# Attention scores of a causal block: the masked part selected by GpSimd after the exponential, products with V two steps behind

## The chip, the core and the metric

One core of one Trainium2 chip. The time is that of the whole program on the device, in microseconds, the median of several runs.

## The reference

A block of three parts over 4 sequences of 1024 tokens of 256 values, with 16 heads of 16 values in the attention and 8 experts (the two best for each token) in the layers around it:

```python
x = x + 0.5 * ffn(layernorm(x))
x = x + attention(layernorm(x))
x = x + 0.5 * ffn(layernorm(x))

# attention
scores = einsum('bhqd,bhkd->bhqk', q, k) / sqrt(16)
scores = scores + where(tril(ones((S, S))) == 0, -1e9, 0)
out = einsum('bhqk,bhkd->bhqd', softmax(scores), v)
```

The change touches the attention between the scores and the product with V, and the order of GpSimd's work beside it.

## The kernel before

Everything is one program on one core; each engine's instructions stand in an order written out by hand, and semaphores join them. First the routing and the experts of the first layer run, then the attention, then routing and experts of the second.

The attention goes batch by batch (`NB` = 4), in each by groups of four heads (`NG` = 4), in each by 12 pieces (`PIECES`, L46): a piece is one tile of 128 keys against up to 512 queries. Half 0 of the queries has pieces 0 to 3, half 1 has pieces 4 to 11. Pieces 0 to 3 and 8 to 11 hold a part of the diagonal (`DIAG`) and have 512, 384, 256 and 128 columns a head; 4 to 7 are full. One piece of one group is a *step*: 48 a batch, 192 in all. Within a step the four heads are taken in units that fill one bank (`EXP_UNITS`, L50): four units of one head, for 256 columns two of two heads, for 128 one of four. A group has 38 units.

For a unit TensorE makes the scores in one of two banks (`score_pe`, L1055); q and k are stacked in bf16 parts, and three more rows subtract the row maximum. On a diagonal piece a second product (L1073) adds a large negative mask to the 128 columns of each head on the diagonal. ScalarE takes the exponential (`exp_act`, L1076) into the ring `PR`, which has room for two steps. Then `value_pe` (L1091) multiplies with V (with a column of ones beside each head's 16 values, for the sum), into one bank for four heads. It stands on TensorE in the step after its own, behind the unit that holds head 1.

The row maxima come from a separate pass, one group ahead: TensorE makes the scores again (`max_pe`, L989, with its own mask product L1002), and VectorE reduces them (`max_dve`, L1013). These pieces are spread over the steps; VectorE then turns and splits the maxima and a DMA puts them in the stacked rows, which the first scores of a group wait for.

Beside that, steps carry work of other batches (`LAST_JOBS`, `NEXT_JOBS`, L1157): the output projection and the routing of the batch before, the projections of q, k and v of the batch after. A job is on TensorE in its step, on ScalarE and VectorE one step later. The rotation of q and k (`rotate_pool`, L828) follows on GpSimd two steps later, the low part (`part3_pool`, L857) six. The ranks of the routing are a job of step 44 (L1158); so VectorE makes the slots (`slot_dve`, L390) in its step 45, and GpSimd (`groups_pool`, L1311) scatters 16 tiles of rows by them at step 46 (`route_pool`, L433) and waits for their landing at step 47. `slot_dve` ends with the routing weights (L429). V is written by `v_dve` (L867) into `VN` and copied to `V` at step 0 of its batch (`v_copy_dve`, L876).

Of the kernel before, what the change touches and what calls it, by code (L numbers as in the profile page):

```python
# [6 lines left out]
F32 = mybir.dt.float32  # L7
# [44 lines left out]
EXP_N = EXP_BEFORE[NP_]  # L52

# [73 lines left out]
def build(nc, x, wq, bq, wk, bk, wv, bv, wo, bo, router_w, w1, w2, fbias, consts, rope, out):  # L127
    ctx = ExitStack()
    with ctx:
# [46 lines left out]
        LGT = sb("LGT", [NE, SEQ], F32)  # L176
# [53 lines left out]
        QB = sb("QB", [P, 2, C], F32)  # L230
        QS = sb("QS", [P, 3, C], F32)
# [12 lines left out]
        def gate(eng, sem_, value):  # L244
# [16 lines left out]
        at = sems("att", "rope_in const qkv qb swap cos sin rot p1 low p2 p3 parts_out0 parts_out1 parts_out2 v_ps vn v stk_in00 stk_in01 stk_in10 stk_in11 "  # L261
                         "mx_ps mx_red m_link m_done m3_link m3 m_out m_row st exp pv ot b7 b7_free a_link biased")
# [170 lines left out]
        def route_pool(pool, s, b, xn=XN, slt=SLT, choices=range(TOPK)):  # L433

            gate(pool, s["route"], 1 + b)
            for c in choices:
                for t in range(TPB):
# [296 lines left out]
        def start_pool(pool, b):  # L734

            pool.wait_ge(ln["r1"]["xn"], TPB * (b + 1))
            for t in range(0, TPB, 2):
                rows = X[:, bass.ds(b * TPB + t, 2), :]
                ins = nc.gpsimd.tensor_tensor(rows, rows, FB[:, :].unsqueeze(1).to_broadcast([P, 2, D]), ALU.add)
            ins.then_inc(ff[1]["biased"], 1)  # L740
# [126 lines left out]
        def v_dve(dve, b, i, bk):  # L867
            dve.wait_ge(at["v_ps"], 4 * b + i + 1)
            for t in range(2):
                ins = nc.vector.tensor_tensor(  # L870
                    VN[:, 2 * i + t, 0:HEADS * VW].rearrange("p (h d) -> p h d", d=VW)[:, :, 0:HD],
# [3 lines left out]

        def v_copy_dve(dve, b, prev):  # L876

            dve.wait_ge(at["vn"], 4 * b + 4)
            if prev:
                dve.wait_ge(at["pv"], 2 + STEPS * b)  # L880
            nc.vector.tensor_copy(V[:, :, :], VN[:, :, :]).then_inc(at["v"], 1)
# [173 lines left out]
        def score_pe(pe, b, step, k):  # L1055
# [11 lines left out]
            for i, h in enumerate(heads):  # L1067
                ins = nc.tensor.matmul(o[:, i, :], STK[g % 2][0:ROWS, h, j * P:j * P + P],  # L1068
                                       STQ[g % 2][0:ROWS, h, q0:q0 + cols], start=(i == 0),
                                       stop=not DIAG[p] and i == len(heads) - 1, skip_group_check=True)  # L1070
# [577 lines left out]
```

## Time and profile before

| | |
|---|---|
| median of 3 runs | 1713.35 us (1711.44 to 1715.68) |
| the profiled execution | 1717.73 us, span 1715.9 us |
| TensorE busy | 1491.2 us (87%) |
| VectorE busy | 1092.1 us (64%) |
| ScalarE busy | 759.4 us (44%) |
| GpSimd busy | 728.6 us (42%) |
| mean granted clock of TensorE | 0.926 |

The span is that from the first to the last instruction of the profiled execution. An engine's busy time is that of its instructions laid together; a product counts from its start to its modelled end, so that products that follow closely overlap. Tenths of busy time stand for each of 40 slices of the span, some 43 us each.

### The profile page before, as it was taken

How to read it: one execution, taken by the hardware profiler on the slowest of the kernel's cores; microseconds unless marked ns; L12 is line 12 of the kernel's file. 1: busy time of each engine (PE TensorE's matmuls, PEld its weight loads, DVE VectorE, ACT ScalarE, POOL GpSimd, SP SyncE). 2: the span in 40 equal slices, each digit the busy share in tenths (PEclk: the TensorE clock that was granted, in tenths of full speed). 3: DMA queues.
4: the chain of work that ended last, by engine and by line, in shares of the span. 5: the costliest groups of instructions: out<-in, count | busy, mean ns of one | idle time of the engine just before them, and what ended most of it. 6: DMA issues, size and time to landing. Idle time of an engine off the chain costs nothing. (4 is left out here: it accounts for less than half of the span.)

```text
span 1715.9 us, 27292 instructions
## 1 busy us (share of the span) xinstructions
PE 1491.2 (87%) x9793; PEld 1047.4 (61%) x9793; DVE 1092.1 (64%) x2543; ACT 759.4 (44%) x1537; POOL 728.6 (42%) x629
## 2 busy tenths in 40 slices
PE   3459999999936899999898999899963999999997
PEld 2249999999934345345443554343332899999996
DVE  7755544554438888788977898777635554455553
ACT  2214444334413356665564556555632344443441
POOL 2764755555545014202623135030144275555663
PEclk8679999999967799999998999999985999999999
DMA  9438433444243112210223112131012354334423
GB/s 342 158 114 268 86 71 72 100 99 99 24 136 100 50 39 66 85 54 26 65 85 103 48 49 76 49 115 53 27 49 99 112 111 99 94 93 99 99 50 116
DMA packets 129869, 157.87 MB, mean 92 GB/s; under 512 B 15514, under 2 KB 118523, under 8 KB 129627
## 3 DMA queue, kind: packets, MB, share of 16 engines
q1 hardware_dynamic: 103192, 120.94, 22.1%
q0 software_dynamic: 24192, 33.77, 10.2%
q8 instruction: 79, 1.29, 0.3%
q10 hardware_dynamic: 2352, 1.42, 0.3%
q14 instruction: 54, 0.44, 0.1%
HBM read 92.45 MB, written 68.87 MB: 94 GB/s over the span
## 5 line engine op out<-in xcount | busy, mean ns | idle before, releaser
L1084 ACT ACTIVATE PR<-bank 128x512 f32<-128x512 f32 (+1 forms) x608 | 329.2, 574 | 222.7 <-PE bank L1073 132.9
L1013 DVE TENSOR_REDUCE MX<-bank 128x1 f32<-128x512 f32 (+3 forms) x608 | 367.1, 655 | 88.8 <-PE bank L998 46.8
L613 DVE CAST HH<-GE 128x512 fp32r<-128x512 f32 x256 | 116.6, 456 | 330.5 <-ACT GE L568 328.5
L568 ACT ACTIVATE GE<-bank 128x512 f32<-128x512 f32 x256 | 153.8, 601 | 339.4 <-PE bank L517 337.5
L701 POOL DMA_INDIRECT token_sum<-YS,GOAL x120 | 206.0, 1717 | 224.5 <-ACT YS L588 186.1
L530 PE MATMUL bank<-W2H,HH 128*128 128x256 f32 x1024 | 289.7, 283 | 1.2 <-DVE HL L615 1.2
L530 PE MATMUL bank<-W2L,HH 128*128 128x256 f32 x1024 | 290.0, 283 | 0.0
L530 PE MATMUL bank<-W2H,HL 128*128 128x256 f32 x1024 | 289.0, 282 | 0.0
L998 PE MATMUL bank<-STK,STQ 96*128 96x512 bf16 (+3 forms) x768 | 231.6, 346 | 36.8 <-DVE MX L1013 25.9
L1068 PE MATMUL bank<-STQ,STK 99*128 99x512 bf16 (+3 forms) x768 | 230.2, 340 | 19.4 <-ACT PR L1084 8.8
L530 PEld LDWEIGHTS bank<-W2H,HH 128*128 128x128 f32 x1024 | 193.4, 189 | 10.1 <-DVE HL L615 1.6
L530 PEld LDWEIGHTS bank<-W2H,HL 128*128 128x128 f32 x1024 | 193.0, 188 | 8.0
L438 POOL DMA_INDIRECT expert_rows<-XN,SLT x112 | 116.7, 1042 | 188.6 <-DVE XN L429 156.1
L998 PEld LDWEIGHTS bank<-STK,STQ 96*128 96x128 bf16 x768 | 69.2, 100 | 206.6 <-DVE MX L1013 120.3
L530 PEld LDWEIGHTS bank<-W2L,HH 128*128 128x128 f32 x1024 | 192.9, 188 | 0.0
L615 DVE TENSOR_TENSOR HL<-GE,HH 128x512 fp32r<-128x512 f32 x256 | 184.2, 720 | 8.8
L1100 PE MATMUL bank<-PR,V 128*32 128x512 f32 (+3 forms) x1536 | 171.2, 519 | 0.2 <-ACT PR L1084 0.2
L517 PE MATMUL bank<-XEH,W1H 128*128 128x512 f32 x512 | 164.3, 402 | 2.8 <-DVE XEL L493 2.8
L517 PE MATMUL bank<-XEL,W1H 128*128 128x512 f32 x512 | 161.2, 396 | 0.0
L517 PE MATMUL bank<-XEH,W1L 128*128 128x512 f32 x512 | 160.8, 395 | 0.0
L1068 PEld LDWEIGHTS bank<-STQ,STK 99*128 99x128 bf16 x768 | 70.4, 99 | 106.5 <-ACT PR L1084 51.8
L637 POOL TENSOR_TENSOR W2L<-WRAW,W2H 128x256 fp32r<-128x256 f32 x112 | 105.5, 942 | 57.0 <-ACT W2H L550 56.9
(147 smaller groups left out, 2192.2 us busy)
## 6 DMA issues: line engine op xcount, KB each, us to landing
WRAW<-in_L_ffn_w_dram SPq DMA_DIRECT2D x32, 1024.0 KB, 8.6
XR<-expert_rows SPq DMA_DIRECT2D x32, 518.0 KB, 5.0
qk_parts<-PT SPq DMA_DIRECT2D x32, 384.0 KB, 2.7
STQ<-qk_parts SPq DMA_DIRECT2D x192, 64.0 KB, 2.3
STK<-qk_parts SPq DMA_DIRECT2D x180, 64.0 KB, 2.2
expert_rows<-ZERO SPq DMA_DIRECT2D x16, 518.0 KB, 13.4
token_sum<-X SPq DMA_DIRECT2D x8, 1024.0 KB, 9.1
X<-in_L_attn_x_dram SPq DMA_DIRECT2D x4, 1024.0 KB, 13.5
```

What stands on the lines that cost most here:

```text
L438: nc.gpsimd.indirect_dma_start(out=xe[:, :], out_offset=bass.IndirectOffsetOnAxis(ap=slt[:, c * TPB + t:c * TPB + t + 1], axis=0), in_=xn[ ...
L517: ins = nc.tensor.matmul(UP[f % 4][:, :], w[:, d, cols], a[k][:, d, :], start=(i == 0), stop=(i == len(ops) - 1))
L530: ins = nc.tensor.matmul(o, h[:, f % 4, rows], w[:, f, :], start=(f == 0 and t % 2 == 0 and i == 0), stop=(f == NF - 1 and i == 2), skip_g ...
L568: nc.scalar.activation(GE[:, f % 2, :], UP[f % 4][:, :], ACT.Gelu_apprx_tanh).then_inc(s["gelu"], 1)
L613: nc.vector.tensor_copy(HH[:, f % 4, :], GE[:, f % 2, :]).then_inc(s["h_hi"], 1)
L615: nc.vector.tensor_tensor(HL[:, f % 4, :], GE[:, f % 2, :], HH[:, f % 4, :].bitcast(F32), ALU.subtract).then_inc(s["h_lo"], 1)
L701: nc.gpsimd.indirect_dma_start(out=acc[ph][:, :], out_offset=bass.IndirectOffsetOnAxis(ap=GOAL[:, k, t:t + 1], axis=0), in_=YS[k][:, t, :] ...
L998: ins = nc.tensor.matmul(o[:, k, :], STQ[g % 2][0:STACK, h, q * P:q * P + P], STK[g % 2][0:STACK, h, c * C:c * C + cols], start=(k == 0), ...
L1013: nc.vector.tensor_reduce(rows, o, AX.X, ALU.max).then_inc(at["mx_red"], 1)
L1068: ins = nc.tensor.matmul(o[:, i, :], STK[g % 2][0:ROWS, h, j * P:j * P + P], STQ[g % 2][0:ROWS, h, q0:q0 + cols], start=(i == 0), stop=not ...
L1084: nc.scalar.activation(PR[:, first:first + len(heads), 0:cols], STB[n % 2][:, 0:len(heads) * cols].rearrange("p (h n) -> p h n", n=cols), ...
L1100: ins = nc.tensor.matmul(PVB[32 * h:32 * h + 32, off:C], V[:, j, (g * GH + h) * VW:(g * GH + h) * VW + 32], PR[:, (step * GH + h) % (2 * G ...
```

## The change

- The mask product of the scores (L1073) is gone. Instead GpSimd goes over the exponentials of a diagonal piece, four heads by 128 columns, and keeps those whose query isn't before the key; the rest becomes 0 (`keep_pool`). It stands at the head of the next step in GpSimd's order and waits for all exponentials of its own step. There are 128 such selections.
- The products with V stand two steps behind the scores, and those of a diagonal piece wait for the selection. The ring `PR` has room for three steps. Copies of finished outputs on ScalarE stand one step later.
- V has two buffers that `v_dve` writes directly; the copy is gone. To make room the routing logits (`LGT`) lie in `QB`.
- The bias additions on GpSimd are cut in four parts, one a step.
- The scatters of routed rows are spread: in batches 1 and 2 eight of them at steps 44 to 47, two a step, for the batch before, the other eight at steps 0 to 3 of the next batch; the wait for their landing is at step 8. In the last batch all sixteen stand behind the last selection.

The mask product of the separate maximum pass stays.

```diff
+KEEP_N = sum(DIAG)
+def keep_count(step):
+    return step // NP_ * KEEP_N + sum(DIAG[:step % NP_])
...
-        PR = sb("PR", [P, 2 * GH, C], F32)
-        V = sb("V", [P, TPB, HEADS * VW + VPAD], F32)
-        VN = sb("VN", [P, TPB, HEADS * VW + VPAD], F32)
+        PR = sb("PR", [P, 3 * GH, C], F32)
+        VS = [sb(f"V{i}", [P, TPB, HEADS * VW + VPAD], F32) for i in range(2)]
...
-            if DIAG[p]:
-                ident16 = ID16[:, :].unsqueeze(1).to_broadcast([P, len(heads), P])
-                ins = nc.tensor.matmul(o[:, :, 0:P], MASK16[:, :], ident16, start=False, stop=True, skip_group_check=True)
             ins.then_inc(at["st"], 1)
+
+        def keep_pool(pool, b, step):
+
+            if not DIAG[step % NP_]:
+                return
+            pool.wait_ge(at["exp"], 2 + EXP_BATCH * b + exp_count(step + 1))
+            rows = PR[:, step % 3 * GH:step % 3 * GH + GH, 0:P]
+            nc.gpsimd.affine_select(rows, rows, [[0, GH], [1, P]], ALU.is_ge, 0.0, base=0,
+                                    channel_multiplier=-1).then_inc(at["keep"], 1)
...
-            act.wait_ge(at["pv"], STEPS * b + step + 1)
+            act.wait_ge(at["pv"], STEPS * b + step)
...
-                    for u in outputs(b, step, 1, prev):
+                    for u in outputs(b, step, 2, prev):
...
-            pe.wait_ge(at["exp"], 2 + EXP_BATCH * b + exp_count(step + 1))
+            if DIAG[p]:
+                pe.wait_ge(at["keep"], KEEP_N * NG * b + keep_count(step + 1))
+            else:
+                pe.wait_ge(at["exp"], 2 + EXP_BATCH * b + exp_count(step + 1))
...
-                        if step:
-                            value_pe(pe, b, step - 1)
+                        if step > 1:
+                            value_pe(pe, b, step - 2)
                         elif prev:
-                            value_pe(pe, b - 1, STEPS - 1)
+                            value_pe(pe, b - 1, STEPS - 2 + step)
...
-                    if h == 1 and step == 0:
-                        v_copy_dve(dve, b, prev)
...
             for step in range(STEPS):
+                if step:
+                    keep_pool(pool, b, step - 1)
+                elif prev:
+                    keep_pool(pool, b - 1, STEPS - 1)
...
-                if pre and step == 14:
-                    bias_pool(pool, b + 1)
+                if pre and step in range(14, 18):
+                    bias_pool(pool, b + 1, [step - 14])
                 if prev and step == 22:
                     norm_pool(pool, ln["r1"], b - 1)
-                if prev and step == 28:
-                    start_pool(pool, b - 1)
-                if prev and step == 46:
-                    route_pool(pool, rt[1], b - 1)
-                if prev and step == STEPS - 1:
-                    for c in range(TOPK):
-                        pool.wait_ge(rt[1][f"scattered{c}"], SCATTERED * b)
-                    pool.sem_inc(rt[1]["sent"], 1)
+                if prev and step in range(28, 32):
+                    start_pool(pool, b - 1, [step - 28])
+                if prev and pre and step in range(44, 48):
+                    route_pool(pool, rt[1], b - 1, choices=[0], tiles=range(2 * step - 88, 2 * step - 86))
+                if b >= 2 and step in range(4):
+                    route_pool(pool, rt[1], b - 2, choices=[1], tiles=range(2 * step, 2 * step + 2))
+                if b >= 2 and step == 8:
+                    sent_pool(pool, b - 1)
...
-            value_pe(pe, NB - 1, STEPS - 1)
+            for n in (2, 1):
+                value_pe(pe, NB - 1, STEPS - n)
...
             batches(groups_pool, pool)
+            keep_pool(pool, NB - 1, STEPS - 1)
+            route_pool(pool, rt[1], NB - 2)
+            sent_pool(pool, NB - 1)
             norm_pool(pool, ln["r1"], NB - 1)
```

## Rows read from the trace of the kernel before

**Rows 1.** The page's first line.
```profile
span 1715.9 us, 27292 instructions
```

**Rows 2.** Windows: stretch, length, busy us (count) of PE, PEld, DVE, ACT, POOL; clock; DMA.
```profile
566.70:1262.30 695.60, 639.26 (x4519) 297.73 (x4518) 547.71 (x1227) 400.56 (x760) 175.06 (x132) 0.95 0.20 60
...
766.90:782.41 15.51, 15.51 (x134) 10.26 (x131) 10.96 (x24) 6.45 (x13) 0.00 (x0) 1.00 0.25 70
782.41:797.00 14.59, 12.33 (x100) 6.05 (x99) 13.95 (x39) 7.30 (x14) 6.44 (x3) 1.00 0.14 39
...
1158.61:1169.76 11.15, 10.44 (x88) 4.72 (x87) 7.18 (x12) 6.31 (x12) 0.00 (x0) 1.00 0.19 52
...
741.88:753.02 11.14, 10.43 (x87) 4.71 (x87) 8.43 (x14) 6.31 (x12) 0.00 (x0) 1.00 0.21 61
```

**Rows 3.** Lines by form: instruction, count, busy us, mean ns, idle before.
```profile
L1073 PE MATMUL bank<-ID,MASK 128*128 128x128 bf16 x256 | 58.3, 228 | 0.0
...
L881 DVE COPY V<-VN 128x2296 f32<-128x2296 f32 x4 | 5.4, 1346 | 0.0
```

**Rows 4.** Timeline of TensorE, one mask product: start, us, instruction.
```profile
1163.73 0.22 PE L1073 MATMUL bank<-ID,MASK 128*128 128x128 bf16 x1
1163.79 0.38 PE L998 MATMUL bank<-STK,STQ 96*128 96x512 bf16 x1
```

**Rows 5.** Line L1100, idle time before it, by what ended it (us, times).
```profile
  ACT PR L1084: 8.4, 31
```

**Rows 6.** Lines by form, GpSimd's memsets.
```profile
L1601 POOL MEMSET VN<- 128x2296 f32 x1 | 2.0, 2012 | 2.3 <-DMA token_sum<-YS,GOAL 2.3
L1604 POOL MEMSET MX<- 128x256 f32 x1 | 0.4, 358 | 0.0
```

**Rows 7.** Timelines where one batch ends, GpSimd and TensorE, for batches 1 and 2.
```profile
925.13 1.15 POOL L438 DMA_INDIRECT expert_rows<-XN,SLT  x1 [36.71 <-DVE XN L429]
...
921.99 0.85 PE L1100 MATMUL bank<-PR,V 128*32 128x384 f32 x8
...
947.54 1.06 PE L1100 MATMUL bank<-PR,V 128*32 128x512 f32 x8
...
1112.87 1.17 POOL L438 DMA_INDIRECT expert_rows<-XN,SLT  x1 [37.14 <-DVE XN L429]
...
1115.63 0.97 POOL L438 DMA_INDIRECT expert_rows<-XN,SLT  x1 [0.30 <-issue]
...
1133.54 1.06 PE L1100 MATMUL bank<-PR,V 128*32 128x512 f32 x8
```

**Rows 8.** Timelines of steps 32 to 34 of batch 0, ScalarE, GpSimd, TensorE.
```profile
696.91 1.15 ACT L1084 ACTIVATE PR<-bank 128x512 f32<-128x512 f32 x2 [0.83 <-PE bank L1073]
...
699.00 1.84 ACT L1084 ACTIVATE PR<-bank 128x384 f32<-128x384 f32 x4
...
696.60 1.78 POOL L834 TENSOR_TENSOR QC<-QB,ROPE 128x512 f32<-128x512 f32 x1 [3.73 <-DVE QS L818]
698.46 1.28 POOL L837 TENSOR_TENSOR QC<-QC,QS 128x512 f32<-128x512 f32 x1
699.69 1.16 POOL L859 TENSOR_TENSOR PT<-QS,PT 128x512 bf16<-128x512 f32 x1
...
703.38 0.64 PE L1100 MATMUL bank<-PR,V 128*32 128x256 f32 x8
```

**Rows 9.** Timeline of VectorE, the same eight instructions beside GpSimd and alone.
```profile
836.30 3.58 DVE L295 TENSOR_SCALAR XN<-X,MV,RSTD 128x256 f32<-128x256 f32 x8
...
1285.40 2.67 DVE L295 TENSOR_SCALAR XN<-X,MV,RSTD 128x256 f32<-128x256 f32 x8
```

**Rows 10.** Timelines of the last steps, ScalarE, TensorE, GpSimd.
```profile
1260.63 1.10 ACT L1084 ACTIVATE PR<-bank 128x512 f32<-128x512 f32 x2 [0.56 <-PE bank L1073]
...
1261.87 0.43 PE L1100 MATMUL bank<-PR,V 128*32 128x128 f32 x8
...
1261.15 1.10 POOL L438 DMA_INDIRECT expert_rows<-XN,SLT  x1 [54.72 <-DVE XN L429]
```

More of the change, by code:

```diff
@@ L431, in slot_dve, with route_pool @@
             assert k.n == SLOT_LINKS, k.n
-        def route_pool(pool, s, b, xn=XN, slt=SLT, choices=range(TOPK)):
+        def route_pool(pool, s, b, xn=XN, slt=SLT, choices=range(TOPK), tiles=range(TPB)):
             gate(pool, s["route"], 1 + b)
             for c in choices:
-                for t in range(TPB):
+                for t in tiles:
                     nc.gpsimd.indirect_dma_start(
@@ L732, in start_dve, with start_pool @@
             nc.vector.tensor_tensor(rows, rows, FB[:, :].unsqueeze(1).to_broadcast([P, NS, D]), ALU.add).then_inc(ff[0]["biased"], 1)
-        def start_pool(pool, b):
+        def start_pool(pool, b, parts=range(4)):
             pool.wait_ge(ln["r1"]["xn"], TPB * (b + 1))
-            for t in range(0, TPB, 2):
-                rows = X[:, bass.ds(b * TPB + t, 2), :]
+            for i in parts:
+                rows = X[:, b * TPB + 2 * i:b * TPB + 2 * i + 2, :]
                 ins = nc.gpsimd.tensor_tensor(rows, rows, FB[:, :].unsqueeze(1).to_broadcast([P, 2, D]), ALU.add)
-            ins.then_inc(ff[1]["biased"], 1)
+                if i == 3:
+                    ins.then_inc(ff[1]["biased"], 1)
         def start_sync(sp, ph, b):
@@ L868, in v_dve @@
             dve.wait_ge(at["v_ps"], 4 * b + i + 1)
+            if i == 0 and b == 1:
+                dve.wait_ge(at["const"], 6)
+            if i == 0 and b > 1:
+                dve.wait_ge(at["pv"], 2 + STEPS * (b - 1))
             for t in range(2):
                 ins = nc.vector.tensor_tensor(
[L871 removed]
+                    VS[b % 2][:, 2 * i + t, 0:HEADS * VW].rearrange("p (h d) -> p h d", d=VW)[:, :, 0:HD],
                     bk[:, t * D:(t + 1) * D].rearrange("p (h d) -> p h d", d=HD),
@@ L1082, in exp_act @@
                 act.wait_ge(at["st"], EXP_BATCH * b + n + 1)
-                first = step % 2 * GH + heads[0]
+                first = step % 3 * GH + heads[0]
                 nc.scalar.activation(PR[:, first:first + len(heads), 0:cols],
@@ L1099, in value_pe @@
             for h in range(GH):
-                ins = nc.tensor.matmul(PVB[32 * h:32 * h + 32, off:C], V[:, j, (g * GH + h) * VW:(g * GH + h) * VW + 32],
-                                       PR[:, (step * GH + h) % (2 * GH), 0:cols],
+                ins = nc.tensor.matmul(PVB[32 * h:32 * h + 32, off:C], VS[b % 2][:, j, (g * GH + h) * VW:(g * GH + h) * VW + 32],
+                                       PR[:, step % 3 * GH + h, 0:cols],
                                        start=(j == 0), stop=(j == 4 * c + 3), skip_group_check=True)
@@ L1148, in proj_dve, with bias_pool @@
             nc.vector.tensor_tensor(rows, bk[:, :].rearrange("p (t d) -> p t d", t=2), rows, ALU.add).then_inc(pj["added"], 1)
-        def bias_pool(pool, b):
+        def bias_pool(pool, b, parts=range(4)):
             pool.wait_ge(ln["att"]["xn"], TPB * (b + 1))
-            nc.gpsimd.tensor_tensor(xb(b), xb(b), BO[:, :].unsqueeze(1).to_broadcast([P, TPB, D]), ALU.add).then_inc(at["biased"], 1)
+            for i in parts:
+                rows = X[:, b * TPB + 2 * i:b * TPB + 2 * i + 2, :]
+                ins = nc.gpsimd.tensor_tensor(rows, rows, BO[:, :].unsqueeze(1).to_broadcast([P, 2, D]), ALU.add)
+                if i == 3:
+                    ins.then_inc(at["biased"], 1)
         LAST_JOBS = {4 + i: ("turn_out", i) for i in range(4)} | {8 + i: ("proj", i) for i in range(4)} \
@@ L1617, in _ @@
             bias_pool(pool, 0)
+            nc.gpsimd.memset(VS[1][:, :, :], 0.0).then_inc(at["const"], 1)
+            pool.wait_ge(at["const"], 5)
+            nc.gpsimd.memset(ones(VS[1]), 1.0).then_inc(at["const"], 1)
+            pool.wait_ge(at["const"], 6)
             batches(groups_pool, pool)
+            keep_pool(pool, NB - 1, STEPS - 1)
+            route_pool(pool, rt[1], NB - 2)
+            sent_pool(pool, NB - 1)
             norm_pool(pool, ln["r1"], NB - 1)
```

25 lines of the change are left out of this document (13 added, 12 removed).

## The prediction

> **What bounds the kernel now.** I read the busy slices first, to find the stretch that the change touches, then windows of it, the forms of its instructions, and the order of instructions in single steps. The attention stretch runs from 566.7 to 1262.3 us. TensorE is busy for 639.3 of its 695.6 us and VectorE for 547.7, ScalarE for 400.6 and GpSimd for 175.1 [rows 1, 2]. There are 192 steps (4 batches, 4 groups, 12 pieces), so 3.62 us each. I cut the stretch into quarters of a group (four steps: pieces 0-3, 4-7 or 8-11). In some, TensorE has no gap at all: 15.51 busy of 15.51. In others VectorE is the fuller one: 13.95 of 14.59 against 12.33 for TensorE. Where there is no side work, TensorE shows 10.44 of 11.15, the rest short waits for exponentials [rows 2]. So in most quarters work taken from TensorE's queue should come out of the time.
>
> **What the change removes.** By the code 22 of a group's 38 score units end in a mask product, 352 in all: 256 of 128 columns, 64 of 256, 32 of 512. A busy time of 228 ns for one of 128 [rows 3] counts the depth of the pipeline again, so I take the distance to the next start: a mask starts at 1163.73 and the next product at 1163.79, 0.06 us [rows 4]. The larger ones I take by their columns at 2.4 GHz, 0.11 and 0.21. A quarter with the diagonal has eight, two and one of them: 8 x 0.06 + 2 x 0.11 + 0.21 = 0.91 us, and 32 such quarters make 29.1 us. Columns alone, 65,536 at 2.4 GHz, would be 27.3.
> Not all is on the path. Four quarters (steps 44-47 and the next 0-3, twice) go to a term below. In seven VectorE paces TensorE (steps 12-15 and 20-27 of the two middle batches, and the cold first one): I give these half, 3.2. The other 21 give 19.1. From that I take off 3: at piece 0 TensorE has to wait for exponentials anyway, two of which take 1.15 [rows 8]. Masks: 3.2 + 19.1 - 3 = **-19.3**, bounds 0 and -29.
>
> **Products with V two steps behind** take the wait for the last exponential off TensorE: its wait ahead of L1100 is 8.4 us for 31 of them [rows 5]. I take half: **-4**. Bounds 0 and -8. ScalarE's wait for a free third of the ring is for a product that TensorE's order puts as far ahead as before, so it costs nothing. The copy of V goes, 4 x 1.35 us on VectorE [rows 3]. But steps 0-3 of batch 1, with it, take 11.14 us, against 11.15 for the same pieces without it [rows 2]. I take 0, bound -5. Memsets of a second V buffer (2.0 us [rows 6]) run while GpSimd has nothing to do, and the bias additions, cut in four, are only moved.
>
> **The selection on GpSimd.** No row shows it. It reads one tile of 128x512 and writes it. Memset gives 358 ns for 256 elements and 2012 for 2296, a slope of 0.81 ns, so 0.57 us for 512; a two-input operation of 512 takes 1.16 to 1.78 [rows 6, 8]. I take **0.85 us**, between the first two since there is one input but a comparison, and 0.57 and 1.78 as ends. There are 128: 109 us more on an engine busy for 175 of 696.
> The Trainium skill, "GPSIMD Engine Reference", section 3.1, speaks against elementwise work there: one-input bodies at best 1.8 cycles an element (an estimate of 0.77 us here), two-input ones 2.6 cycles (1.1 us). The two-input row of 1.16 us [rows 8] agrees with it; for a selection no row does. By its 0.77 the sum below would be 1708, at 1.1 us about 1715.
>
> What waits for it? The product of step s runs in step s+2, where before that of s+1 stood. Between the end of the exponentials of step 33 of batch 0 (700.84) and that place (703.38) are 2.54 us, the shortest distance I found inside a batch [rows 8]. 0.85 fits, if GpSimd is free. It is in order, so I went through its queue.
> 1. **Scatter of routed rows.** At step 44 GpSimd now waits for the routing of the last batch, and the selection of step 44 is queued behind that wait. VectorE makes the routing in its step 45, and the first scatter starts at 925.13. TensorE wants the product of step 44 in step 46, at 921.99 [rows 7]. So it stands still for some 6.5 us; part of that it stood before too, a little later, for the row maxima. Then each GpSimd step has two scatters, 2 x (0.97 + 0.30), and a selection with 0.1 between: 3.5 us, for eight steps (44-47, 0-3). The selection of step 3 ends at 925.13 + 8 x 3.5 = 953.1; the product that uses it stands where one of 947.54 stood: 5.7 us late. One batch on: 1112.87 + 28.0 = 1140.9, against 1133.54: 7.4 [rows 7]. TensorE's own queue is full afterwards, so it is not caught up. **+13**; ends +8 with a selection of 0.57, and +28 with 1.78.
> 2. **Rotation queued before the next selection.** Step 33: exponentials of 32 end at 698.06, selection 0.95, rotation 1.78 + 1.28, low part 1.16, selection of 33: 704.2 against 703.38. The other batches come out at 0.1. **+1**, ends 0 and 9.
> 3. **Rotations and low parts themselves come later**, after a selection that waits for exponentials. After the statistics at step 22 the first low part comes some 1.4 us later than VectorE now takes it, in the two middle batches. With smaller ones: **+2**, ends 0 and 8.
> 4. **VectorE beside GpSimd.** Normalizing eight tiles takes 2.67 us in the tail with GpSimd idle, 3.58 while it adds [rows 9]. The selection adds 0.85 us in 3.6 to such overlap: **+2**, ends 0 and 5.
> 5. **Tail.** The last two products wait for two selections: exponentials of step 46 end at about 1261.2, so 1262.2, 1263.1, product 0.43: 1263.6 against 1262.3. The last sixteen scatters start at about 1263.1 instead of 1261.15, and the statistics queued behind them feed the norm [rows 10]. **+2**, ends 1 and 4.
>
> **Sum.** -19.3 - 4 + 13 + 1 + 2 + 2 + 2 = -3.3. The profiled execution took 1717.7 us (span 1715.9), 4.4 above the median of the three runs, 1713.35. Against its own time that is 1714.4; as a median 1713.35 - 3.3, so **1710 us**. The likeliest case's own range is 1702 to 1718.
>
> **Rivals.**
> - *A dear selection makes it slower.* Price per us of selection: 16 steps of term 1, 3 of term 2, 2 of the tail, 21 us. Break-even is at 0.85 + 3.3/21 = 1.0 us, slower by 0.3% from 1.25. At 1.78 it gives 1710 + 20 = **1730**. For it: every two-input row of 512 elements costs 1.16 or more [rows 8]. Against: one input. Chance 0.22.
> - *GpSimd is cheap and the masks count in full.* At 0.57 the 21 steps give 6 back, masks 29 instead of 19.3: **1695**. For it: the gapless quarters. Against: the routing gate, which does not hang on the selection. Chance 0.22.
> - *The change doesn't do what it says on the path.* The masks leave, but exponentials and maxima pace the steps, and only 7 us come out: 1713 - 7 - 2 + 20 = **1724**. For it: VectorE at 13.95 of 14.59. Against: 15.51 of 15.51. Chance 0.13.
> - *The forecast*, 0.43.
>
> **How the numbers follow.** A measurement of this kernel tells about 0.3%, 5 us, from no change: 1708.2 to 1718.5. Of the forecast's 0.43 about 0.17 lies below, 0.25 within, 0.01 above. The cheap case is below (0.22), the dear one mostly above (0.20, 0.02 within), the third above but for 0.03. Faster 0.39, same 0.30, slower 0.31. The range runs from 1695 to 1730.
>
> **What would show it.** Quarters without a gap shrink from 15.51 to about 14.6. The selection's mean is 0.6 to 1.1 us. In step 46 of the middle batches TensorE idles until GpSimd's first two scatters and a selection are over, and eight steps keep a period of 3.5 us. The stretch shortens by about 5 us, and the tail from the last product to the norm grows by 2. Wrong it would be by a selection beyond 1.25 us, by a routing ready before step 44's selection is due, or by diagonal quarters that keep their lengths.

## The result, and the profile after

The changed kernel takes 1720.34 us (median, 1718.47 to 1726.15), the kernel before 1715.68 us (1710.19 to 1720.47) in runs beside it. The ratio is 1.0036 with a 95% interval of 1.0025 to 1.0046: it is slower, by 0.36% or some 6 us. The forecast was 3.3 us faster. The time lies in the range from 1695 to 1730, the sign does not.

First the page of the changed kernel: its first line, then its groups of the selection and of the products with V.

```profile
span 1720.0 us, 26742 instructions
...
L1082 POOL TENSOR_SCALAR_AFFINE_SELECT PR<-PR 128x512 f32<-128x512 f32 x128 | 83.8, 656 | 319.7 <-ACT PR L1093 319.6
...
L1112 PE MATMUL bank<-PR,V 128*32 128x512 f32 (+3 forms) x1536 | 172.4, 523 | 16.3 <-POOL PR L1082 15.5
```

One selection takes 656 ns. Against [rows 1] the span is 4.1 us longer. The products with V now wait 15.5 us for GpSimd. The 8.4 us of [rows 5] are no measure for that: nearly all of them are waits of weight loads (PEld), which run beside other products. Counted by products alone, as on this page, the wait for exponentials before was 0.2 us.

Windows of the changed kernel, with the columns of [rows 2]: the attention stretch; steps 8 to 11 and 12 to 15 of batch 1; then steps 44 to 47 of batch 1 and 0 to 3 of batch 2, where the routed rows are sent.

```profile
569.00:1265.08 696.08, 621.49 (x4160) 278.04 (x4159) 553.05 (x1223) 398.40 (x760) 251.50 (x268) 0.94 0.20 60
766.60:781.63 15.03, 15.03 (x114) 8.55 (x111) 11.14 (x23) 8.27 (x16) 1.94 (x3) 1.00 0.20 57
781.63:796.82 15.19, 13.43 (x97) 6.80 (x94) 14.08 (x38) 6.76 (x14) 5.89 (x8) 0.89 0.19 52
917.13:936.71 19.58, 12.56 (x81) 4.96 (x78) 10.77 (x38) 5.76 (x12) 9.96 (x11) 0.74 0.31 96
936.71:947.97 11.26, 9.71 (x75) 3.78 (x74) 7.87 (x15) 6.17 (x12) 9.54 (x12) 1.00 0.73 226
```

TensorE has 17.8 us less to do in the stretch than before (621.5 against 639.3). Yet from the first score product to the last product with V it takes 696.1 us, where the same marks lay 695.1 us apart before (566.8 and 1261.9). So the expected gain was not lost to work on TensorE: it came back as gaps. One is in the fourth row, 12.56 us busy of 19.58, at a granted clock of 0.74. Steps 44 to 47 took 14.48 us before, counted from their first score product to that of the next four steps. Of the 4.1 us by which the span grew, the stretch has 1.0, what lies ahead of it 2.2 (569.0 against 566.8) and what lies behind it 0.9.

### The profile page after: what moved, and what is told of

The parts are those of the page before. It is cut to its first block and busy times, and to the rows that moved or that the text cites. A ratio compares the mean times of both kernels' runs of the same rounds, so it can differ in the third digit from the quotient of the medians.

```text
span 1720.0 us, 26742 instructions
## 1 busy us (share of the span) xinstructions
PE 1472.3 (86%) x9441; PEld 1027.2 (60%) x9441; DVE 1095.7 (64%) x2539; ACT 756.9 (44%) x1537; POOL 808.0 (47%) x771
## 5 line engine op out<-in xcount | busy, mean ns | idle before, releaser
L1082 POOL TENSOR_SCALAR_AFFINE_SELECT PR<-PR 128x512 f32<-128x512 f32 x128 | 83.8, 656 | 319.7 <-ACT PR L1093 319.6
L1112 PE MATMUL bank<-PR,V 128*32 128x512 f32 (+3 forms) x1536 | 172.4, 523 | 16.3 <-POOL PR L1082 15.5
```

The costliest lines, as they stand in the source:

```text
L1112: ins = nc.tensor.matmul(PVB[32 * h:32 * h + 32, off:C], VS[b % 2][:, j, (g * GH + h) * VW:(g * GH + h) * VW + 32], PR[:, step % 3 * GH + ...
```

## Experiments

All ratios are to the kernel before, run beside each version. Where a text gives microseconds for a difference of ratios, with bounds in brackets, these are taken from the 95% intervals. The traces show one execution of each version.

| kernel | ratio | 95% interval |
|---|---|---|
| changed | 1.0036 | 1.0025 to 1.0046 |
| before_no_mask | 0.9910 | 0.9881 to 0.9940 |
| after_mask_back | 0.9960 | 0.9943 to 0.9977 |
| after_no_select | 0.9873 | 0.9846 to 0.9900 |
| scatter_later | 0.9982 | 0.9965 to 0.9999 |
| select_apart | 0.9954 | 0.9938 to 0.9969 |
| select_twice | 1.0194 | 1.0171 to 1.0218 |
| scatter_later_max7 | 1.0042 | 1.0026 to 1.0059 |
| mask_back_max7 | 1.0028 | 1.0015 to 1.0041 |
| select_first4 | 0.9995 | 0.9980 to 1.0010 |
| select_last4 | 1.0006 | 0.9992 to 1.0019 |
| select_not_8_9 | 0.9959 | 0.9942 to 0.9976 |
| select_first4_later | 0.9954 | 0.9937 to 0.9971 |
| select_where_free | 0.9950 | 0.9932 to 0.9968 |

### What the masks and the order bring

before_no_mask, from the kernel before. It leaves the causal mask of the exponentials out:

```diff
-                                       stop=not DIAG[p] and i == len(heads) - 1, skip_group_check=True)
-            if DIAG[p]:
-                ident16 = ID16[:, :].unsqueeze(1).to_broadcast([P, len(heads), P])
-                ins = nc.tensor.matmul(o[:, :, 0:P], MASK16[:, :], ident16, start=False, stop=True, skip_group_check=True)
+                                       stop=i == len(heads) - 1, skip_group_check=True)
```

> The kernel before without the mask product of the scores (L1073) and nothing in its place: the causal mask is left out of the exponentials, so the time is that of the masks alone. My prediction's step (masks lie on TensorE's path): 19 us less. Theory C (they end in other waits: at each group's first scores the row maxima come by a DMA round trip that starts with a turn at step 9, so what TensorE gains in steps 10 and 11 is lost; in steps 12-15 and 20-28 of the middle batches VectorE paces): 5 to 9 us less.

Its steps 8 to 11 of batch 1 (window):

```profile
763.43:778.02 14.59, 14.59 (x122) 9.53 (x120) 10.89 (x24) 6.40 (x13) 0.00 (x0) 1.00 0.26 74
```

That quarter went from 15.51 [rows 2] to 14.59 us: 0.92, where the working said 0.91. Over the whole kernel the masks bring 0.90%, 15 us (10 to 20): between the two values expected, nearer to 19. In the profiled execution, which at 1693.65 us is the fastest of four with a median of 1700.31, the stretch is 24.7 us shorter (670.86 against 695.60), so the sum is not known to better than those bounds.

after_mask_back, from the changed kernel: no selection, the mask products are there again, and a product with V waits for its exponentials. It is the new order alone (two steps behind, ring of three, two V buffers, GpSimd's other work cut up and spread).

```diff
-                                       stop=i == len(heads) - 1, skip_group_check=True)
+                                       stop=not DIAG[p] and i == len(heads) - 1, skip_group_check=True)
+            if DIAG[p]:
+                ident16 = ID16[:, :].unsqueeze(1).to_broadcast([P, len(heads), P])
+                ins = nc.tensor.matmul(o[:, :, 0:P], MASK16[:, :], ident16, start=False, stop=True, skip_group_check=True)
...
-            if not DIAG[step % NP_]:
-                return
+            return
...
-            if DIAG[p]:
-                pe.wait_ge(at["keep"], KEEP_N * NG * b + keep_count(step + 1))
-            else:
-                pe.wait_ge(at["exp"], 2 + EXP_BATCH * b + exp_count(step + 1))
+            pe.wait_ge(at["exp"], 2 + EXP_BATCH * b + exp_count(step + 1))
```

> The changed kernel with the mask product back on TensorE and no selection: products two steps behind, ring of three, two V buffers, scatters spread. Against the kernel before it is the change of order alone. My prediction: 4 us less. If the second step of distance buys nothing because the scores in front of the product wait for the same exponentials: within 2 us of the kernel before.

0.40% faster, 7 us (4 to 10); the forecast had 4, with 8 as an end.

after_no_select has the last two parts of that diff without the first: no selection and no mask product. The causal part is left out of the exponentials.

> The changed kernel without any selection (the causal part is left out of the exponentials; products with V wait for the exponentials alone), with the scatters where the change put them. If the selections and what is queued around them cost the time: 8 to 12 us below the changed kernel, for the gate of the routing then holds up no product. If the rest of the change (order two steps behind, V in two buffers, GpSimd's work cut up) costs it: within 3 us of the changed kernel.

0.9873, or 21.8 us under the kernel before (17 to 26). The forecast's two gains sum to 23.3. **The gains were sized about right.** Then what selections cost is the distance from here to the changed kernel, 1.63% or 28 us (23 to 33), where the terms 1 to 5 summed to 20 and the expectation had 8 to 12.

### Waiting for the selection, or only having it there

select_apart: GpSimd makes each selection at its place and time, but on another tile, and the products with V wait for exponentials alone.

```diff
-            rows = PR[:, step % 3 * GH:step % 3 * GH + GH, 0:P]
-            nc.gpsimd.affine_select(rows, rows, [[0, GH], [1, P]], ALU.is_ge, 0.0, base=0,
+            if b or step:
+                pool.wait_ge(at["keep"], KEEP_N * NG * b + keep_count(step))
+            nc.gpsimd.affine_select(APART2, APART, [[0, GH], [1, P]], ALU.is_ge, 0.0, base=0,
...
-            if DIAG[p]:
-                pe.wait_ge(at["keep"], KEEP_N * NG * b + keep_count(step + 1))
-            else:
-                pe.wait_ge(at["exp"], 2 + EXP_BATCH * b + exp_count(step + 1))
+            pe.wait_ge(at["exp"], 2 + EXP_BATCH * b + exp_count(step + 1))
```

The wait that is added is GpSimd's for its own selection before; where two selections follow closely the gap between them is 0.18 us with it and without it. The causal part is left out of the exponentials here too.

> The changed kernel with every selection in its place and with its wait, but made on another tile, so that the products with V wait for the exponentials alone (the causal part is left out). It takes away what waits for the selection and leaves what the selection does beside: VectorE slowed by GpSimd's use of the shared interface, rotations and norms queued behind it. The changed kernel stands at 1.0036 of the kernel before, the one without selections at 0.9873. Theory D (waits for selections): most of the 28 us come back, 0.988 to 0.991. Theory E (VectorE beside GpSimd: the split of the row maxima takes 10.0 us instead of 4.2 in its one two-input subtraction, and this chain ends in the first scores of each group): only the routing gate's 10 us come back, 0.996 to 0.999.

It splits the price in halves. Products that wait for selections cost 1.0036 - 0.9954 = 0.82%, 14 us (11 to 17). The mere presence of the selections costs 0.9954 - 0.9873 = 0.81%, also 14 us (9 to 19). The ratio lies just under what theory E had, and far from theory D.

The **second half** is seen in the groups by form of VectorE, in the stretch. First the version without selections (busy, mean ns), then the changed kernel:

```profile
L300 DVE TENSOR_SCALAR XN<-X,MV,RSTD 128x256 f32<-128x256 f32 x48 | 17.9, 444 | 1.1 <-POOL RSTD L308 1.1
L1023 DVE TENSOR_TENSOR MX<-MX 128x16 f32<-128x16 f32 x16 | 5.9, 371 | 0.6
L1054 DVE TENSOR_TENSOR MR<-MR,M 32x128 f32<-32x128 f32 x16 | 4.5, 279 | 0.5
L1050 DVE SCALAR_TENSOR_TENSOR MR<-bank,M 32x128 f32<-32x128 f32 x16 | 4.5, 279 | 0.6
```

```profile
L300 DVE TENSOR_SCALAR XN<-X,MV,RSTD 128x256 f32<-128x256 f32 x48 | 23.1, 551 | 1.1 <-POOL RSTD L308 1.1
L1054 DVE TENSOR_TENSOR MR<-MR,M 32x128 f32<-32x128 f32 x16 | 10.3, 642 | 0.5
L1023 DVE TENSOR_TENSOR MX<-MX 128x16 f32<-128x16 f32 x16 | 6.9, 431 | 0.6
L1050 DVE SCALAR_TENSOR_TENSOR MR<-bank,M 32x128 f32<-32x128 f32 x16 | 4.5, 278 | 0.6
```

The normalisation grows from 17.9 to 23.1 us and the 32x128 subtraction from 279 to 642 ns in the mean. The line below it, an operation of the same size that reads a PSUM bank, does not change. The timelines at step 33 of batch 0 in the changed kernel show how, first VectorE, then GpSimd:

```profile
699.82 0.35 DVE L1052 CAST M<-MR 32x128 bf16<-32x128 f32 x1
700.20 1.14 DVE L1054 TENSOR_TENSOR MR<-MR,M 32x128 f32<-32x128 f32 x1
701.38 0.54 DVE L1056 CAST M<-MR 32x128 bf16<-32x128 f32 x1
```

```profile
700.04 1.16 POOL L865 TENSOR_TENSOR PT<-QS,PT 128x512 bf16<-128x512 f32 x1
701.15 0.69 POOL L1082 TENSOR_SCALAR_AFFINE_SELECT PR<-PR 128x512 f32<-128x512 f32 x1
702.02 0.99 POOL L1082 TENSOR_SCALAR_AFFINE_SELECT PR<-PR 128x512 f32<-128x512 f32 x1 [0.18 <-ACT PR L1093]
```

The subtraction ends at 701.34, after GpSimd's low part has ended at 701.20; the cast that follows it ends at 701.92, after the selection's 701.84. Here a short operation waits out a whole one of GpSimd. What the subtraction waits for is the low part, an addition. Without selections the same addition ran from 698.97 to 700.14, and the subtraction at 700.35 took 0.28 us: the selection and the rotation ahead of it had moved the addition on to the subtraction. So a selection costs in two ways, beside VectorE itself and by shifting other work of GpSimd. The Trainium skill, "SBUF — State Buffer", section "Who interferes with whom", says that a VectorE instruction with two SBUF inputs contends with a GpSimd instruction that reads SBUF. The trace agrees, with 642 against 279 ns for two SBUF operands and 278 against 279 where one operand is in PSUM.

These are small sums on VectorE, which is busy some 13 us more; the table of its forms has 5.8 of them in the subtraction and 5.2 in the normalisation. How do they reach TensorE? One way is a chain: the subtraction makes the row maxima that go out by DMA to the next group's scores, and TensorE waits for them at the group's start. But most of it goes another way. Two of the waits of TensorE in the stretch (what waits, for what: us, times, longest), without selections and then in select_apart:

```profile
PE bank L801 <- DVE V L880: 6.9, 4, 3.4
PE bank L1071 <- DMA STQ<-max_rows: 2.7, 4, 1.4
```

```profile
PE bank L803 <- DVE V L882: 9.4, 4, 4.7
PE bank L1073 <- DMA STQ<-max_rows: 4.0, 4, 2.1
```

All waits of products sum to 8 us more with the selections present (62 against 54). The wait for the maxima's DMA has 1.3 of them. The waits for VectorE in its ordinary work have more: +3.0 for banks of the maximum pass that it has yet to read, +2.8 for the bank of the turned rows, +2.5 at the projections of V, +1.2 for normalised rows. The wait for the transfers of q and k, which stand behind the rotations, went down instead, by 2.5.

By steps, the same two traces differ most here: steps 32 to 35 by +1.3, +1.5 and +1.3 us in batches 0 to 2, steps 12 to 15 by +1.9, +0.3 and +0.6, steps 24 to 27 of batches 1 and 3 by +1.6 and +1.1. Two of these go with a lower granted clock as well (12 to 15 of batch 0, 0.81 against 0.89; 24 to 27 of batch 3, 0.86 against 1.00), and one is given back right behind (36 to 39 of batch 2 are 1.45 us shorter). So it is shown that the presence costs 14 us and that VectorE is slowed; that all 14 come by way of VectorE is likely, not shown. No run keeps the selections and takes away only their effect on VectorE, or only the shift of GpSimd's other work.

The **first half** is where the routed rows are sent. Waits for selections of the changed kernel in the stretch (PEld is the weight load of a product, PE the product itself), and of the version scatter_later, in which all sixteen transfers stand in the first eight steps of the next batch:

```profile
PEld bank L1112 <- POOL PR L1082: 21.2, 20, 6.9
PE bank L1112 <- POOL PR L1082: 15.5, 7, 6.6
```

```profile
PEld bank L1112 <- POOL PR L1082: 3.9, 12, 1.3
PE bank L1112 <- POOL PR L1082: 1.3, 2, 0.8
```

```diff
-                if prev and pre and step in range(44, 48):
-                    route_pool(pool, rt[1], b - 1, choices=[0], tiles=range(2 * step - 88, 2 * step - 86))
-                if b >= 2 and step in range(4):
-                    route_pool(pool, rt[1], b - 2, choices=[1], tiles=range(2 * step, 2 * step + 2))
-                if b >= 2 and step == 8:
+                if b >= 2 and step in range(8):
+                    route_pool(pool, rt[1], b - 2, choices=[step // 4], tiles=range(2 * (step % 4), 2 * (step % 4) + 2))
+                if b >= 2 and step == 9:
```

> The changed kernel with one thing moved: all sixteen scatters of routed rows stand at steps 0 to 7 of the next batch, two a step, and the wait for their landing at step 9, so that no selection is queued behind the wait for the routing. Theory A (the routing gate): in the changed kernel TensorE stands still for 6.57 us in step 46 of batches 1 and 2, where 2.6 and 2.2 us stood before; the quarters 44-47 go back from 19.6 and 19.3 us to about 14.5, the following quarters lose what they had caught up, and the time falls by 6 to 8 us against the changed kernel, to below that of the kernel before. Theory B (the gate only hides other waits: the row maxima of the next group come 929.8 anyway): the gap moves to the first scores of the next batch and the time falls by 2 us or less.

0.54% came back, 9 us (6 to 13), as theory A had it; in the traces steps 44 to 47 and the next 0 to 3 go from 30.84 to 26.87 us and from 30.47 to 26.21. The timelines of GpSimd and TensorE in the changed kernel show what was there:

```profile
925.02 1.15 POOL L443 DMA_INDIRECT expert_rows<-XN,SLT  x1 [28.12 <-DVE XN L434]
926.47 0.99 POOL L443 DMA_INDIRECT expert_rows<-XN,SLT  x1 [0.30 <-issue]
927.46 0.66 POOL L1082 TENSOR_SCALAR_AFFINE_SELECT PR<-PR 128x512 f32<-128x512 f32 x1
928.29 0.98 POOL L443 DMA_INDIRECT expert_rows<-XN,SLT  x1 [0.17 <-issue]
929.58 0.98 POOL L443 DMA_INDIRECT expert_rows<-XN,SLT  x1 [0.30 <-issue]
930.55 0.67 POOL L1082 TENSOR_SCALAR_AFFINE_SELECT PR<-PR 128x512 f32<-128x512 f32 x1
```

```profile
919.29 1.07 PE L1112 MATMUL bank<-PR,V 128*32 128x512 f32 x8
...
928.18 1.94 PE L1112 MATMUL bank<-PR,V 128*32 128x512 f32 x8 [6.58 <-POOL PR L1082]
```

The gate of the prediction, to a few tenths: GpSimd waits 28.12 us for the routing, then come two transfers, the selection of step 44 at 927.46, and the product it holds at 928.18 after 6.58 us of idle TensorE. The selections then come every 3.1 us. The gap has an after-effect that the prediction did not price: from 928.2 to 932.0 the granted clock is 0.50, the lower level of 1.2 GHz, with TensorE busy all the time.

### The price per microsecond of selection

select_twice has a second selection, on another tile, ahead of each:

```diff
+            if b or step:
+                pool.wait_ge(at["keep"], KEEP_N * NG * b + keep_count(step))
             rows = PR[:, step % 3 * GH:step % 3 * GH + GH, 0:P]
+            nc.gpsimd.affine_select(APART2, APART, [[0, GH], [1, P]], ALU.is_ge, 0.0, base=0,
+                                    channel_multiplier=-1)
             nc.gpsimd.affine_select(rows, rows, [[0, GH], [1, P]], ALU.is_ge, 0.0, base=0,
```

> The changed kernel with a second selection of the same size, on another tile, ahead of each one: 0.66 us more on GpSimd for each of 128. It gives the price of the selection's length. My prediction put 21 us of time on each us of length, so 14 us more. If the overlap with VectorE's chain of maxima counts in every group, more: 20 us or above. If the length of the selection hardly matters (only waits of other kinds queued ahead of it do): under 7 us.

1.58% more than the changed kernel, 27 us (23 to 32) for 0.66 us each: 41 us per us of selection, where the rival of the dear selection had 21. The prediction's slope gives 14; the 20 or above stood for an overlap that counts in every group. Its waits in the stretch against the 21.2 and 15.5 above:

```profile
PEld bank L1118 <- POOL PR L1088: 35.8, 23, 7.4
PE bank L1118 <- POOL PR L1088: 27.9, 16, 7.1
```

TensorE waits 12.4 us more at the products. The other 15 are not at them. Its products of the maximum pass and of the V projection wait 6 and 2.6 us longer for VectorE, while the wait for the maxima's DMA is shorter than in the changed kernel (2.2 against 4.2): here too the maxima's DMA is not where the time goes.

### A reserve at the row maxima

If the maxima's chain is late, finish their last piece one step earlier (7 instead of 8), in scatter_later and in the order alone.

```diff
-MAX_FIRST, MAX_LAST = -2, 8
+MAX_FIRST, MAX_LAST = -2, 7
```

> The scatters at steps 0 to 7 and the maximum pass of the next group ended one step earlier (its join at piece 7, its turn and split at piece 8), so that the row maxima's way over VectorE and DMA has a step of reserve before the first scores of a group. If that chain ends the wait at group starts, where TensorE stands still for 2.2 us (batch 1, step 0) and then runs at 1.2 GHz: 8 to 14 us less than with the scatters moved alone, which took 0.998 of the kernel before. If the gaps come from elsewhere: within 3 us of it.

> Masks on TensorE, no selection, products two steps behind (0.996 of the kernel before), with the maximum pass ended one step earlier. Without selections VectorE's chain isn't slowed, so if the chain matters only through the selection, it gains nothing: within 3 us of that one. If the round trip bounds the group start in any case, it gains 5 us or more here too.

Both got slower, by 0.60% and 0.68%, where a gain of 8 to 14 us and no change had been expected. So it is no cure and no test of the chain: the same work falls into fewer steps (in the first, 12 to 15 are 1.4 to 3.2 us longer), and the maxima's DMA, now earlier in SP's order, leaves 0.7 to 2.1 us after its data is there in 11 of 17 groups, where it left after 0.03 in scatter_later. What it says of the chain stays open.

### Which selections are dear

select_first4 selects only in a group's first four steps and has mask products in steps 8 to 11; select_last4 the reverse.

```diff
+CHOSEN = [DIAG[p] and p in (0, 1, 2, 3) for p in range(NP_)]
+MASKED = [DIAG[p] and not CHOSEN[p] for p in range(NP_)]
...
-            if not DIAG[step % NP_]:
+            if not CHOSEN[step % NP_]:
...
-            if DIAG[p]:
+            if CHOSEN[p]:
                 pe.wait_ge(at["keep"], KEEP_N * NG * b + keep_count(step + 1))
```

The mask product stands under `if MASKED[p]`. For select_last4 the list is (8, 9, 10, 11). In these runs theory A is that a selection costs where it meets other work, B that each has a fixed price.

> The changed kernel, but GpSimd selects only in the first four steps of each group (64 selections); the causal part of steps 8 to 11 of each group is again a mask product on TensorE, and their products with V wait for the exponentials alone. Theory A (the selection costs where it meets something: the short VectorE operations that make the row maxima of the next group, at steps 8 and 9, and GpSimd's indirect transfers at steps 44 to 47): those 64 selections cost most of the 28 us, so this version should be near the order change alone (0.996) less half of what the mask products cost there (0.43%) plus some 4 us of the selections that stay: 0.994, about 1705 us, with the stretch from the row maxima's subtraction to the first scores back at its length before, and no 6.5 us gap in TensorE at 921 and 1110 us. Theory B (every selection costs the same, by its length on GpSimd and beside VectorE, wherever it stands): half of 28 us stays, 0.9960 - 0.0043 + 0.0081 = 1.000, about 1716 us.

> The opposite half: GpSimd selects only in the last four steps of each group (8 to 11), the first four have mask products again. Theory A: nearly all of the 28 us stays and half of the mask products' gain is gone: 0.9960 - 0.0043 + 0.0140 = 1.006, about 1726 us, slower than the changed kernel. Theory B: 1.000, about 1716 us, as with the other half. The two ratios should sum to that of the changed kernel and that of the order change alone (1.9996) if the two halves act independently.

Theory A, as put there, failed: 0.9995 and 1.0006, both as theory B had them, and the halves add up (2.0001 against 1.9996). Yet the wait at steps 44 to 47 was gone in the first (14.75 and 14.22 us for them, 19.58 and 19.27 in the changed kernel). Waits for selections in the stretch, select_first4 and select_last4:

```profile
PEld bank L1117 <- POOL PR L1087: 8.9, 11, 2.9
PE bank L1117 <- POOL PR L1087: 5.5, 4, 2.6
```

```profile
PEld bank L1117 <- POOL PR L1087: 16.0, 11, 6.9
PE bank L1117 <- POOL PR L1087: 13.6, 3, 6.6
```

GpSimd's timeline of select_first4 shows where the first version's wait went:

```profile
936.00 0.97 POOL L445 DMA_INDIRECT expert_rows<-XN,SLT  x1 [0.31 <-issue]
937.28 0.97 POOL L445 DMA_INDIRECT expert_rows<-XN,SLT  x1 [0.30 <-issue]
938.26 0.66 POOL L1087 TENSOR_SCALAR_AFFINE_SELECT PR<-PR 128x512 f32<-128x512 f32 x1
```

This selection is that of step 0 of the next batch, whose exponentials ended at 934.63. It stands behind ten transfers (eight of steps 44 to 47, two of step 0 of the next batch) from 925.59 on. The gate was not removed, it caught the next selection in the queue. So each half alone pays for the same transfers, and that both came out as B had them need not mean a fixed price. select_first4_later moves the transfers of select_first4 as in scatter_later:

```diff
-                if prev and pre and step in range(44, 48):
+                if b >= 2 and step in range(8):
```

> The version with selections in the first four steps of each group alone, with the routing transfers of the first choice moved out of steps 44 to 47: all sixteen stand in the next batch's first eight steps, two in each. The claim: in the version before this one (0.9995) the first selections of batches 2 and 3 stood behind ten transfers in GpSimd's queue (935 to 944 us), which took the place of the wait at steps 44 to 47, so moving them brings some 2.5 us for each of two batches: 0.9995 - 0.0029 = 0.9966, about 1710 us, and TensorE's wait for selections near 931 to 945 us falls from 5.8 us to about 1 us. The rival, that every selection has its fixed price wherever it stands: 0.9995, no change.

The wait that is left in the stretch:

```profile
PEld bank L1117 <- POOL PR L1087: 0.8, 3, 0.4
```

0.9954, faster than select_first4 by 0.41%, 7 us (3 to 11), with the wait at the weight loads down from 8.9 to 0.8 us and that at the products from 5.5 to nothing. A price that is the same wherever the selection stands is refuted. What moving the transfers would do without any selection was not run. At steps 8 and 9 the row maxima are made, so select_not_8_9 (scatter_later with mask products there) tests them:

```diff
+CHOSEN = [DIAG[p] and p in (0, 1, 2, 3, 10, 11) for p in range(NP_)]
```

> The changed kernel with its second choice of the routing transfers later (as in the run with all sixteen in the next batch's first eight steps, 0.9982), and mask products again at steps 8 and 9 of each group alone, those next to the making of the row maxima. Theory A: two sixteenths of the mask gain per group come back as cost (32 of 128, 0.22%), and some 0.4% is won by leaving the row maxima alone: 0.996, about 1709 us, and the 32x128 subtraction of the maxima is at 0.28 us again. If the row maxima's chain is not what costs, it is slower than 0.9982 by the masks: 1.000, about 1716 us.

0.9959 against 0.9982 of scatter_later: 4 us faster, though 32 of 128 mask savings, some 4 us, are given up. The subtraction was back at 4.9 us for 16 from 10.3, and steps 32 to 35 of batch 0 at 11.69 us from 13.08. The intervals touch, so this one is likely rather than sure. The waits of products say what came back: 4.3 us at banks of the maximum pass, 3.0 at the turned rows, 1.1 at the maxima's DMA; 3.3 us were lost again at the transfers of k.

select_where_free also avoids the normalisation (12 to 15) and the statistics (22, 23):

```diff
+MASK_STEPS = (8, 9, 12, 13, 14, 15, 20, 21, 22, 23, 32, 33, 44, 45)
+CHOSEN = [DIAG[s % NP_] and s not in MASK_STEPS for s in range(4 * NP_)]
```

> As the version without selections at steps 8 and 9 (0.9959), and also mask products in place of selections at steps 12 to 15 (VectorE normalises the next batch's rows there) and 22 and 23 (GpSimd waits for the statistics of rows there): 14 of 32 steps of a batch that touch the diagonal have mask products, 18 have selections. Theory A (a selection costs where it meets something): from the stretches of steps 12 to 15 some 3.4, 0.4 and 1.1 us come back, from steps 20 to 27 of batches 2 and 3 some 2.9 us: 0.9959 - 0.0045 = 0.991, about 1701 us, faster than any version that computes the reference so far. The rival, that a selection costs as much as the mask product that it replaces wherever it stands: no change from 0.996, about 1709 us.

0.9950, within the uncertainty of 0.9959; the forecast of 0.991 failed. The quarters that were named did get shorter (steps 12 to 15 by 1.2, 0.4 and 1.1 us, 20 to 27 of batches 2 and 3 by 1.8 and 1.4). In others it was lost again: the stretch is 682.0 us against 681.6. Steps 40 to 43 of batch 1, select_not_8_9 and then select_where_free (windows):

```profile
892.50:908.32 15.82, 12.96 (x79) 4.70 (x77) 12.70 (x50) 9.22 (x19) 0.00 (x0) 0.89 0.00 0
```

```profile
891.01:908.36 17.35, 14.49 (x79) 4.84 (x77) 12.89 (x50) 9.21 (x19) 0.00 (x0) 0.80 0.00 1
```

The same 79 products take 1.53 us longer at a granted clock of 0.80 against 0.89. It is so in three of the four batches (+1.5, +1.5, +1.3).

## Why the prediction was wrong, point by point

**Masks, -19.3.** Right in mechanism and place (0.92 against 0.91 in the gapless quarter), and likely some 4 us too large in sum: 0.90%, 15 us (10 to 20). With the changed kernel's order, the difference of after_no_select and after_mask_back gives 0.87%, 15 again (9 to 20). Each interval alone still holds 19.3. The changed kernel's own quarter is 15.03 and not 14.6 because of its order; in after_mask_back it is 15.93 with all masks, 0.9 more.

**Order, -4.** 7 us (4 to 10), inside the ends, but its reason did not hold, so that it came out is partly luck. The 8.4 us of [rows 5] are waits of weight loads (8.1) and hardly of products (0.2), so they were not idle time of TensorE, and in after_mask_back 5.2 of them are left. What got shorter there are the waits of products at banks of the maximum pass, from 25.4 to 17.8 us, and for exponentials at the scores, from 9.0 to 6.3.

**Selection's length, 0.85 us.** 0.656, towards the end of 0.57, and under the 0.77 that the prediction estimated from the Trainium skill, "GPSIMD Engine Reference", section 3.1; here the measurement decides. By my own slope of 21 this should have taken 4 us off the sum, to some 7 us faster, so the miss is 13 us and not 9.

**1, the gate, +13, and 5, the tail, +2.** Place and length of the first wait as worked out. The period was 3.1, not 3.5 us, and the quarter behind the gate is shorter (11.26 against 13.39, 11.20 against 12.08 before): the sentence "TensorE's own queue is full afterwards, so it is not caught up" was only partly true. (Two of its subtractions are off by a tenth: 953.1 - 947.54 is 5.6, 1140.9 - 1133.54 is 7.3.) Moving the transfers gives 9 us, and all waiting of products, 14 us, stands against 16 forecast for the terms 1, 2 and 5. From the last product with V to the end the kernel takes 454.9 us (1720.0 - 1265.1) where it took 454.0 [rows 1, 10]: 0.9 of the 2 forecast for the tail.

**3 and 4: +2 and +2. Here the prediction failed.** The step is "The selection adds 0.85 us in 3.6 to such overlap: +2", together with "With smaller ones: +2" ahead of it. The cost of selections that no product waits for was 14 us (9 to 19) against these 4. I priced the overlap from one long operation, the normalisation [rows 9], and by its share of time, and I took VectorE's added time for the kernel's. I did not follow short operations: one of 0.28 us that must wait for one of 0.66 or more is not slowed by a share of itself but by up to 0.9 us (1.14 for 0.28). VectorE was busy 12.5 us more, and TensorE's waits grew by 8: by some 9.5 where it needs a bank or a tile from VectorE and by 1.3 at the maxima's DMA, with 2.5 less at the transfers of q and k. The remaining distance to 14 is not placed by these single executions. The slope of 21 came out at 41 us per us since it counted only steps in which a product waits for its selection.

**Rivals.** The dear selection had its mechanism half right: it was dear per us, not long. That the masks' work is hidden is refuted by 0.9910. The cheap selection was a fact, 0.656 us, but its 1695 us was not, because "GpSimd is cheap" is not the same as "its work is free".

Together: -15 - 7 + 14 + 14 = +6, as measured. That it closes is no separate check: with the 0.87% for the masks the four are the differences along one row of ratios, from the kernel before over after_mask_back, after_no_select and select_apart to the changed kernel. Each has an interval of some 3 to 5 us to either side.

**What is open.** The traces lay the cost somewhat differently from the medians. In the stretch of single executions, select_apart is only 5.8 us over after_no_select, in part because at two places the latter had a low clock (steps 0 to 3 of batch 1, and 40 to 43 of batch 3, 2.4 us each), which would make 10.7. That the second half came by slowed operations of VectorE is argued from these traces; the order of GpSimd's own work shifted as well, and the two were not parted. And most versions with the new order reach the first score product 1 to 3 us later than the kernel before (569.0 against 566.8 in the changed kernel), also without selections (569.9); no run was made for that. It is half of the 4.1 us by which the profiled span grew.

## What to carry to other kernels

Work moved to an idle engine has three prices: its own length where something waits for it, everything that stands ahead of it in that engine's queue (go through what that queue waits for, and look also at the next item when you mask one), and what it does to the operations of an engine that it slows. Price the last operation by operation: a short one can wait for a whole one of the other engine. Then look for where the full engine waits for the slowed one. Here the new order with mask products (0.9960), selections in the first four steps with the transfers later (0.9954), or masks left where GpSimd or VectorE have other work (0.9950), are all faster than both kernels and not to be told from one another; the plain change is not.

## What the runs showed of the hardware

A selection of 128x512 on GpSimd takes 656 ns, less than an addition of two tiles of that size (1.16 us and more [rows 8]).

VectorE's 32x128 subtraction of two SBUF tiles takes 0.28 us alone and up to 1.15 us beside an addition of GpSimd (0.64 us in the mean of 16 in the changed kernel); the operation of the same size that reads one operand from PSUM stays at 0.28.

The granted clock of TensorE falls in places that the work alone does not explain. Steps 40 to 43 of batch 3 in the changed kernel and in scatter_later (windows):

```profile
1245.12:1255.83 10.71, 8.82 (x54) 2.42 (x53) 3.58 (x33) 8.86 (x19) 0.25 (x1) 1.00 0.00 0
```

```profile
1237.06:1250.04 12.98, 11.43 (x54) 2.98 (x53) 3.58 (x33) 8.94 (x19) 0.26 (x1) 0.74 0.00 0
```

It is the same code, and the four steps before take 10.62 us in both traces. One has the full clock of 2.4 GHz throughout, the other is at 1.2 GHz for a part (0.50 from 1243.0 to 1247.0), and takes 2.3 us longer. In both, TensorE had waited for exponentials twice shortly before, 0.20 and 0.23 us. So a single quarter in a single trace can shift by 1.5 to 2.3 us without a difference in the code of these steps, against some 6 us for this whole change.
